# Order of the small projection jobs and of VectorE's passes inside the slots of an attention stream

### Which function is being tuned?

```python
q = (x @ Wq).reshape(b, s, H, K)
k = (x @ Wk).reshape(b, s, H, K)
v = (x @ Wv).reshape(b, s, H, D)
scores = jnp.einsum('bqhk,bshk->hbqs', q, k) / np.sqrt(K).astype(np.float32)
scores = jnp.where(scores == 0, jnp.float32(-1000000000.0), scores)
att = jax.nn.softmax(scores, axis=-1)
o = jnp.einsum('hbqs,bshd->bqhd', att, v).reshape(b, s, H * D)
o = o @ Wo + bo
```

### What was edited?

The rests of a slot's projections move behind the maximum pass on VectorE. Jobs "v", "t", "x" and "s" move from place 1 to place 2, behind the transposes, on TensorE and ScalarE. The own image's key and query jobs for head pairs 1 to 3 go to slots 0 to 14 (they were in slots 1 to 17). The peer image's 24 value jobs go to two of three slots from slot 59 on (they were in every slot from 58 on). No arithmetic changes.

```diff
--- before.py
+++ after.py
@@ -65,7 +65,9 @@
 NORM_SLOT = 22
 TOKENS_SLOT = 33
 SETUP_SLOTS = (25, 26, 28, 29, 31, 32)
-KEY_SLOTS = (2, 4, 5)
+OWN_KEYS = ((0, 1, 2, 3), (4, 5, 7, 8), (10, 11, 13, 14))
+PEER_KEYS = 56
+PEER_VALUES = 59
 HIDDEN_STEP = 3
 STAGED = 3
 
@@ -124,27 +126,30 @@
     for s in range(STREAM + 10):
         if s % 3 == 0 and 0 <= s // 3 - 3 < ALL_CHUNKS:
             jobs.append((s, 0, "o", 0, s // 3 - 3))
-        if s % 6 == 1 and s // 6 + 1 < PAIRS:
+        for p, slots in enumerate(OWN_KEYS):
+            if s in slots[:NC]:
+                jobs.append((s, 0, "k", p + 1, slots.index(s)))
+            if s == slots[NC]:
+                jobs.append((s, 0, "q", p + 1, 0))
+        if s % 6 == 1 and 4 <= s // 6 + 1 < PAIRS:
             jobs.append((s, 0, "q", s // 6 + 1, 0))
-        if s % 6 in KEY_SLOTS:
-            if s // 6 + 1 < 4:
-                jobs.append((s, 0, "k", s // 6 + 1, KEY_SLOTS.index(s % 6)))
-            if 0 <= s // 6 - 9 < 4:
-                jobs.append((s, 0, "k", 4 + s // 6 - 9, KEY_SLOTS.index(s % 6)))
+        if s % 6 in (2, 4, 5) and 0 <= (s - PEER_KEYS) // 6 < 4:
+            jobs.append((s, 0, "k", 4 + (s - PEER_KEYS) // 6, (2, 4, 5).index(s % 6)))
         if s < PHASE:
-            jobs.append((s, 1, "v", s // 3, s % 3))
-        if 0 <= s - 58 < PHASE:
-            jobs.append((s, 1, "v", H0 + (s - 58) // 3, (s - 58) % 3))
+            jobs.append((s, 2, "v", s // 3, s % 3))
+        if s % 3 != 1 and 0 <= s - PEER_VALUES < 3 * PHASE // 2:
+            m = 2 * ((s - PEER_VALUES) // 3) + (s - PEER_VALUES) % 3
+            jobs.append((s, 2, "v", H0 + m // 3, m % 3))
         if s in SETUP_SLOTS:
             jobs.append((s, 2, "w", 0, SETUP_SLOTS.index(s)))
         if 0 <= s - TOKENS_SLOT < NC:
-            jobs.append((s, 1, "t", 0, s - TOKENS_SLOT))
+            jobs.append((s, 2, "t", 0, s - TOKENS_SLOT))
         for g in range(GROUPS - 1):
             if s == look_slot(g) - 1:
-                jobs.append((s, 1, "x", 0, g))
+                jobs.append((s, 2, "x", 0, g))
             if s == look_slot(g) + 1 and g < GROUPS_IN:
                 jobs.append((s, 2, "d", 0, g))
-        jobs += [(s, 1, "s", 0, 2 * lt + side) for lt in range(LOOKS_IN) for side in range(2)
+        jobs += [(s, 2, "s", 0, 2 * lt + side) for lt in range(LOOKS_IN) for side in range(2)
                  if s == tile_slot(lt) + 3 * side]
     return jobs
 
@@ -1122,9 +1127,6 @@
                     if is_pair(JOBS[i]):
                         rest(i)
                 for s in range(STREAM + 10):
-                    for i in jobs_at(s, 0):
-                        if is_pair(JOBS[i]):
-                            rest(i)
                     cc = s // 3 - 3
                     if s % 3 == 0 and 0 <= cc < ALL_CHUNKS:
                         at = 3 * cc % UNITS
@@ -1150,6 +1152,9 @@
                             out=mring[:, s % 3, 0:SEQ], in0=ring[:, s % 2, 0:SEQ], in1=mring[:, s % 3, 0:SEQ],
                             scale=-1.0 / math.sqrt(K0), scalar=3.0e38, op0=ALU.add, op1=ALU.min,
                             accum_out=rowmax[:, s % UNITS:s % UNITS + 1]).then_inc(masked, 1)
+                    for i in jobs_at(s, 0):
+                        if is_pair(JOBS[i]):
+                            rest(i)
                     for g, k in post_steps(s, 1):
                         post_step(g, k)
                     beside_stream(s)
```

### Where does the old version spend its time?

How to read it: one execution, slowest core, us unless ns; L and a number is a source line. 1 busy time by engine, 2 the same in 40 slices (tenths; PEclk the granted TensorE clock), 3 DMA queues, 4 the chain that set the end, 5 groups by cost and what they waited for, 6 DMA issues and landing times.

```text
span 1189.4 us, 17103 instructions; the slowest of 8 cores (1178.7 to 1189.4 us)
## 1 busy us (share of the span) xinstructions
PE 967.1 (81%) x5316; PEld 721.5 (61%) x5316; DVE 857.0 (72%) x3606; ACT 674.9 (57%) x993; POOL 148.5 (12%) x259
## 2 busy tenths in 40 slices
PE   2669999999889999799789888946567348889996
PEld 2557877887667777586667666733346324555553
DVE  1345556678988779979997999465996678877751
ACT  0267778888757778678668776613223022444443
POOL 0000000001221011202220222001433040000000
PEclk9889999999989999999989998958778568888887
DMA  4322211121112221111111111000000100000000
GB/s 108 72 60 59 51 33 24 25 48 24 37 33 62 49 60 24 25 24 25 25 25 25 24 24 25 1 1 0 1 1 5 21 3 0 1 1 1 1 7 13
DMA packets 40696, 31.22 MB, mean 26 GB/s; under 512 B 16579, under 2 KB 40222, under 8 KB 40606
## 3 DMA queue, kind: packets, MB, share of 16 engines
q1 hardware_dynamic: 39302, 29.02, 10.9%
q10 hardware_dynamic: 1304, 1.11, 0.4%
HBM read 4.36 MB, written 0.52 MB: 4 GB/s over the span
## 4 chain that ended last, share of the span: by engine, by line
PE 47%; DVE 39%; issue 5%; ACT 3%; SPq 2%; DMA 2%; POOL 0%; DVEq 0%; ACTq 0%
PE ps L1490 38%; PE ps L1706 6%; DVE rings L1149 6%; DVE stage L1215 4%; DVE rings L1146 3%; DVE best L1213 2%; DVE sims L1172 2%; DVE stage L1420 2%; DVE top L1196 2%; DVE top L1168 2%; DVE top L1176 2%; DVE sims L1193 2%; SPq L560 1%; ACT rings L726 1%; PE ps L1529 1%
## 5 line engine op out<-in xcount | busy, mean ns | idle before, releaser
L1490 PE MATMUL ps<-pt_whole,v_all 114*128 114x342 f32 x864 | 278.1, 458 | 0.0
L1490 PEld LDWEIGHTS ps<-pt_whole,v_all 114*128 114x128 f32 x864 | 161.8, 194 | 68.0 <-issue 4.9
L1149 DVE CUSTOM_DVE_ANT_0 rings<-rings 114x1025 f32<-114x1025 f32 x144 | 182.3, 1266 | 5.0
L841 ACT ACTIVATE rings<-rings,rowmax 114x1025 f32<-114x1025 f32 x144 | 165.3, 1148 | 28.4 <-DVE rowmax L1149 28.4
L726 ACT ACTIVATE pt_whole<-ps 114x1026 f32<-114x1026 f32 x144 | 148.0, 1028 | 55.8 <-PE ps L1706 53.5
L726 ACT ACTIVATE rings<-ps 114x1026 f32<-114x1026 f32 (+1 forms) x146 | 149.7, 1025 | 48.7 <-PE ps L1529 25.1
L1706 PEld LDWEIGHTS ps<-ident,rings 114*114 114x114 f32 x1296 | 141.4, 138 | 32.8 <-issue 24.6
L1706 PE MATMUL ps<-ident,rings 114*114 114x114 f32 x1296 | 155.7, 267 | 0.0
L1146 DVE TENSOR_SCALAR rings<-rings 114x1025 f32<-114x1025 f32 x144 | 101.5, 705 | 64.0 <-ACT rings L726 63.8
L939 ACT ACTIVATE big<-ps 114x684 f32<-114x684 f32 (+1 forms) x108 | 75.5, 739 | 102.2 <-PE ps L1490 101.1
L1420 DVE TENSOR_REDUCE stage<-ps 114x1 f32<-114x342 f32 (+1 forms) x216 | 99.2, 508 | 35.4 <-PE ps L1490 35.3
(11 more groups left out here) (255 smaller groups left out, 1422.4 us busy)
## 6 DMA issues: line engine op xcount, KB each, us to landing
q_high<-pair_high SPq DMA_DIRECT2D x96, 85.5 KB, 2.1
q_rest<-pair_rest SPq DMA_DIRECT2D x96, 85.5 KB, 2.2
k_all<-pair_high SPq DMA_DIRECT2D x48, 85.5 KB, 2.1
k_all<-pair_rest SPq DMA_DIRECT2D x48, 85.5 KB, 2.2
base<-in_position_table SPq DMA_DIRECT2D x1, 513.0 KB
w_vo<-in_L_attn_Wv ACTq DMA_DIRECT2D x1, 512.0 KB
w_o<-in_L_attn_Wo ACTq DMA_DIRECT2D x1, 512.0 KB
routes<-in_L_ffn_W_q SPq DMA_DIRECT2D x2, 256.0 KB
```

What stands on the lines that cost most here:

```text
L841: nc.scalar.activation(mring[:, u % 3, 0:SEQ], mring[:, u % 3, 0:SEQ], ACT.Exp, bias=rowmax[:, u % UNITS:u % UNITS + 1], scale=-1.0, accum ...
L1149: nc.vector.tensor_tensor_reduce(out=mring[:, s % 3, 0:SEQ], in0=ring[:, s % 2, 0:SEQ], in1=mring[:, s % 3, 0:SEQ], scale=-1.0 / math.sqrt ...
L1490: return nc.tensor.matmul(out_, lhsT, rhs, start=start, stop=stop)
```

### How fast was the old version?

| | |
|---|---|
| time, median of 3 runs | 1184.15 us (1183.74 to 1185.0) |
| profiled execution | 1191.24 us, span of its slowest core 1189.4 us |
| spans of the 8 cores | 1178.7 to 1189.4 us |
| PE, DVE, ACT busy | 967.1 us (81%), 857.0 us (72%), 674.9 us (57%) |
| the chain that ended last | PE 47%, DVE 39%, issue 5%, ACT 3% |
| DVE masking pass L1146, x144 | 101.5 us, 705 ns each |
| DVE maximum pass L1149, x144 | 182.3 us, 1266 ns each |
| DVE rest L1118, x48 | 24.5 us, 509 ns each |

### What was expected?

Stream limited early by TensorE, later by TensorE and VectorE waiting for each other. Gains: 7 us (key transfers), 4 us (rest of early part) and 14 us (later), 25 us, less about 3 us new waits, gave 1162 us, range 1145 to 1181.

### Did it help?

Slower: a run takes 1.8% more time than it did.

The changed kernel took 1205 us against 1184 us: the ratio is 1.0182, 95% interval 1.0165 to 1.02.

The account below looks back on a forecast made before the run.

Parts of the forecast that it names:

- 3 us of new waits: Stream: a rest ends 1.97 us later, the two passes' time, and the next job may meet it; about 3 us.
- VectorE stands 68.2 us waiting for a projection's copy, and most of this goes: Stream, slot heads: VectorE waits 68.2 us, 28 times, for a projection's copy; behind the maximum pass most of this goes.
- TensorE's waits for a rest and for an output block go: Stream, mostly bank 7: TensorE's 32.9 us for rests and 15.7 + 13.6 us for output blocks are removed.
- The 69.8 us that I called idle time of TensorE: Stream: TensorE's waits for rests, output blocks and key transfers together, 69.8 us, which can't all come back.
- The strongest way to the other side: Expert part: late rests hold the next slot's output block; 1 us in 20 slots gives 1190 us; slower overall 0.11.
- the 14 us that I had put on the later part: Stream from 340 us on: a gain of 3.5% of 400 us, 14 us.
- 7 us for the key transfers: Stream: the 7.6 us of waits for key transfers go, as keys come one to three slots earlier; counted 7 us.

### Why the forecast of a gain was wrong

The forecast was 1162 us, 25 us of gain with 3 us of new waits against it. Measured was a loss of 1.8%, about 21 us.

- **The main cause: the rest of a projection, put behind VectorE's two passes, held bank 7 while the next job of the same slot waited, and behind that job the next scores.** With the rest put back first and all else as changed, the kernel took 1162.77 us, 0.9785 of the kernel before measured beside it; as changed it took 1205 us, 1.0182 of the kernel before. With the rest moved alone, on the kernel before, it took 1268.02 us, ratio 1.0681. The order on VectorE alone decides the sign.
- **The step that failed is a term of the sum: 3 us for a rest that ends 1.97 us later.** It measured 45.2 us of stream (715.3 us from the first to the last maximum pass as changed, 670.1 us with the rest put back first). I had looked at the lateness of one instruction and not at the loop that it closes: scores, copy, two passes, rest, the job that closes the slot in the same bank, next scores. Of the 143 slots between the passes 37 had a projection and a later job in bank 7; they averaged 5.98 us in the changed kernel and 4.52 us with the rest first, 54 us together. The 7 with a projection alone lost another 5 us. The 99 without a projection got 14 us shorter together, presumably because delayed work caught up there.
- **The step "VectorE stands 68.2 us waiting for a projection's copy, and most of this goes" did not bring what it was counted for.** The row went, but the masking pass's wait for scores rose from 51.4 to 107.9 us. The wait had not been the kernel's loss: while it stood, TensorE's next job in bank 7 was let through as early as it could be. With the rest first that wait is still 46.2 us, and the stream is 45.2 us shorter than as changed.
- **The step "TensorE's waits for a rest and for an output block go" held only in part, and its sum was too large.** With the rest put back first, the weight loads' wait for rests fell from 32.9 to 12.0 us, but their 29.3 us of waiting for output blocks only to 25.2 us (23.4 us as changed). The 69.8 us that I called idle time of TensorE were mostly waits of weight loads, which overlap the matmuls; the matmuls' own rows for the same waits were 19.1, 13.7, 12.0 and 7.6 us, 52.4 us together, and all of TensorE's idle time in the stream before was 65.8 us.
- **The strongest way to the other side was told only in part.** I let VectorE's lag of nearly a slot, in 20 slots of the expert part, hold the output block of the next slot and delay the next scores. The lag was there (in slot 103, with a query projection and a similarity job, VectorE came to the passes without idle time, and TensorE's wait for the rest was 4.22 us), but the job held was the one in the same slot, and it needed no lag: 8.7 us of the loss fell in the first six slots, where VectorE had neither lag nor expert work. Its sum does not come out either: 20 us more than is won would be 1204 us, not 1190 us.

The first six slots of the changed kernel and, below, with the rest put back first (core 2; length, then PE, PEld, DVE, ACT, POOL busy, clock, DMA share, GB/s):

```profile
57.11:94.93 37.82, 27.26 (x127) 23.02 (x128) 15.15 (x30) 21.24 (x32) 0.00 (x0) 0.72 0.28 63
```

```profile
58.24:82.26 24.02, 21.51 (x126) 17.20 (x126) 14.75 (x29) 20.58 (x32) 0.00 (x0) 0.93 0.45 103
```

For the same work TensorE stood still for 10.6 us in place of 2.5 us, and its matmuls took 27.26 us in place of 21.51 us at a granted clock of 0.72 in place of 0.93.

- **What held: moving value, similarity and transposing jobs behind the transposes gains.** That alone gave 1181.8 us, ratio 0.9949, and cut TensorE's wait for rests from 32.9 to 11.7 us. It gained 9.4 us of stream, though, less than the 14 us that I had put on the later part.
- **What held: keys made earlier and peer values spread.** Slots 5, 11 and 17, each followed by scores of a new head pair, took 8.0, 6.7 and 6.6 us before and 3.1, 4.3 and 4.4 us with new slots and the rest first. The own image's keys came two to five slots earlier, not one to three. The stream goes from 686.5 us with only those jobs' places changed to 670.1 us with the new slots as well; 10.8 us of that are in slots 0 to 23 and 6.1 us in slots 54 to 101. I had counted 7 us for the key transfers, and nothing for the spread values by themselves.
- With the rest first these parts gave 25.8 us of stream. That this is near the 25 us forecast is partly luck: the forecast counted on the moved rest, which these 25.8 us do without, and counted nothing for the spread values.

### What carries over to other kernels?

Before an instruction is moved back on an engine, look for the buffer that it releases and for who asks for that buffer next in its own fixed order; if that one stands ahead of the work that feeds the engine, what is put in front of the release lies in the loop. An engine's wait at the head of a short releasing instruction may be the cheapest wait in the kernel: compare what it delays with what it lets go. The Perfetto Trace Analysis page of the Trainium skill says under "Matmuls" that independent groups of matmuls should rotate through different banks, so that emptying one overlaps the next. In the changed kernel all projections and the jobs that close a slot share one bank, and TensorE's matmuls waited 42.9 us in it for rests, which agrees; a second bank for the jobs was not tried here.

### What did the runs show of the hardware?

A wait of TensorE can be followed by a stretch at half clock. In slot 103 of the changed kernel, with a query projection and a similarity job in bank 7, it stood still for 4.22 us, and the next 3.44 us had a granted clock of 0.51. Windows of core 2, the busy stretch ahead, the wait, and two stretches behind it:

```profile
577.14:579.04 1.90, 1.90 (x13) 1.33 (x11) 1.90 (x18) 1.24 (x2) 0.00 (x0) 1.00 0.00 0
579.04:583.26 4.22, 0.00 (x1) 0.00 (x0) 4.15 (x18) 1.03 (x1) 2.84 (x5) 1.00 0.00 2
583.26:586.70 3.44, 3.44 (x8) 2.37 (x9) 1.03 (x7) 0.60 (x1) 2.54 (x7) 0.51 0.45 100
586.77:590.00 3.23, 3.23 (x20) 2.58 (x20) 1.94 (x5) 2.92 (x5) 0.00 (x0) 1.00 0.49 109
```

The fall comes behind the wait, not in it, and the first three score matmuls took 1.84 us, where they took 0.70 us in the same slot of the kernel before. A wait of 2.64 us in the kernel before left the clock at full:

```profile
564.42:567.06 2.64, 0.00 (x1) 0.00 (x1) 2.60 (x21) 0.75 (x2) 0.39 (x2) 1.00 0.01 3
567.06:569.90 2.84, 2.84 (x18) 2.29 (x19) 2.81 (x10) 1.41 (x2) 2.84 (x8) 1.00 0.41 92
```

One of 1.73 us, with the rest put back first, was followed by 0.55:

```profile
541.00:542.73 1.73, 0.00 (x0) 0.00 (x0) 1.70 (x11) 1.03 (x1) 0.38 (x2) 1.00 0.01 5
542.73:546.10 3.37, 3.37 (x9) 2.40 (x10) 3.28 (x12) 0.60 (x1) 3.31 (x9) 0.55 0.45 101
```

So the length of the wait right ahead did not decide it; what else does was not tried. TensorE: Matmul & The Clock Gate of the Trainium skill says under "What's actually happening" that the array runs at 1.2 or 2.4 GHz by how busy it has been of late. The traces agree with two levels: 1.00 is 2.4 GHz, and 0.51 and 0.55 are stretches mostly at 1.2 GHz.
